# One ScalarE copy taken from behind the key silus to ahead of them, in the delta stage of a four-layer kernel on one core

## The edit

The call of `copy_gated(g - 2)` that stood in slot 14 of each period is taken out of the list of slots and stands in slot 13 instead, behind `copy_blocks` and ahead of the two silus of the query and key columns. The chunk is the same: slots 13 and 14 belong to one chunk `g`, and `turn_gated(g - 2)`, for which the copy waits, is in TensorE's slot 13 already. The other three calls stay in slots 2, 5 and 9.

```
@@ scalar engine, loop over slots @@
-                    if slot in (2, 5, 9, 14) and is_chunk(g - 2):
+                    if slot in (2, 5, 9) and is_chunk(g - 2):
                         copy_gated(g - 2)
...
                     if merge is not None and slot == 13:
                         copy_blocks(merge)
+                    if slot == 13 and is_chunk(g - 2):
+                        copy_gated(g - 2)
                     if front is not None:
```

## What the kernel has to compute

```
mixed = jax.nn.silu(jnp.sum(windows * conv_w[None, None], axis=2))
q, k, v = jnp.split(mixed, [KEY_DIM, 2 * KEY_DIM], axis=-1)
...
def step(state, inp):
    q_t, k_t, v_t, g_t, b_t = inp
    state = state * jnp.exp(g_t)[:, :, None, None]
    kv_mem = jnp.einsum('bhd,bhde->bhe', k_t, state)
    delta = (v_t - kv_mem) * b_t[:, :, None]
    state = state + jnp.einsum('bhd,bhe->bhde', k_t, delta)
    out_t = jnp.einsum('bhd,bhde->bhe', q_t, state)
...
core = norm_w * (core * rms_inv) * jax.nn.silu(z_heads)
return core.reshape(Bx, Tx, VALUE_DIM) @ w_out
```

## Baseline

| | us |
|---|---|
| median of 3 runs | 3851.72 |
| lowest and highest | 3851.08, 3855.5 |
| the profiled execution | 3852.4 |
| its span, first to last instruction | 3850.5 |
| TensorE busy in the span | 3585.6 (93%) |
| VectorE, ScalarE, GpSimd busy | 2884.1, 2310.9, 1948.8 |
| one period, between the waits of slot 15 at 2358.28 and 2394.14 | 35.86 |
| from the first to the last period with a full load (1400 to 3600 us): TensorE busy | 2113.7 of 2200 |

### Profiler output for the unedited kernel

The page is one execution under the profiler, slowest core; times in us unless marked ns, Lnnn a source line. Parts: engine busy times, 40 slices in busy tenths (PEclk is TensorE's granted clock), DMA queues, the critical chain, the costliest instruction groups (busy, mean ns, idle before and its releaser), DMA issues. The chain is left out here.

```text
span 3850.5 us, 69510 instructions
## 1 busy us (share of the span) xinstructions
PE 3585.6 (93%) x22926; PEld 2257.6 (59%) x22926; DVE 2884.1 (75%) x6989; ACT 2310.9 (60%) x6075; POOL 1948.8 (51%) x4645
## 2 busy tenths in 40 slices
PE   7999999998897689999999999999999999999789
PEld 3233323324554467777777777777777777777545
DVE  6888888883325478888888888888888888888633
ACT  2266666675133566677677677667667667666420
POOL 2000000001304387777777777777777777777310
PEclk9699999998798799999999999999999999999989
DMA  3100000000632011111111111111111111111100
GB/s 112 54 18 17 17 18 18 9 1 8 238 94 85 16 23 40 30 34 39 30 39 34 30 40 33 30 40 33 30 41 32 30 41 33 29 41 24 44 6 17
DMA packets 271636, 148.70 MB, mean 39 GB/s; under 512 B 222385, under 2 KB 251058, under 8 KB 270002
## 3 DMA queue, kind: packets, MB, share of 16 engines
q1 hardware_dynamic: 268210, 135.88, 13.2%
q0 software_dynamic: 3072, 8.39, 0.7%
HBM read 102.30 MB, written 41.68 MB: 37 GB/s over the span
## 5 line engine op out<-in xcount | busy, mean ns | idle before, releaser
L1916 POOL TENSOR_TENSOR dl_blocks_tmp<-dl_blocks_l,dl_blocks_x 128x60 f32<-128x60 f32 (+24 forms) x1984 | 734.6, 370 | 334.4 <-DMA dl_blocks_l<-lm_dram 193.7
L1921 POOL TENSOR_TENSOR dl_blocks_x<-dl_blocks_x,dl_blocks_tmp 128x60 f32<-128x60 f32 (+24 forms) x1984 | 707.3, 357 | 155.5
L540 DVE TENSOR_REDUCE part_max<-mx 128x1 f32<-128x512 f32 x1024 | 637.0, 683 | 83.3 <-PE mx L396 83.2
L472 ACT ACTIVATE normed_t<-sc 128x1024 f32<-128x1024 f32 x512 | 496.3, 1021 | 224.2 <-PE sc L409 223.9
L2103 DVE SCALAR_TENSOR_TENSOR dl_conv<-dl_raw,dl_weights,dl_conv 128x512 f32<-128x512 f32 x768 | 574.7, 776 | 14.6 <-ACT dl_conv L1813 3.9
L1583 PE MATMUL prep<-normed_t,dl_weights 128*128 128x512 f32 x1024 | 485.2, 597 | 5.3 <-ACT dl_conv L1813 4.3
L1762 ACT ACTIVATE dl_q_state<-rec_a,t_neg_decay 128x128 f32<-128x128 f32 x512 | 160.0, 364 | 399.3 <-DVE dl_r L2003 399.3
L396 PE MATMUL mx<-k_t,q_t 96*128 96x512 bf16 x1024 | 375.7, 402 | 16.0 <-DVE part_max L540 8.8
L377 POOL TENSOR_TENSOR v_staged<-v,v_bias 128x256 f32<-128x256 f32 x16 | 11.5, 721 | 694.8 <-PE o_ps L421 694.7
L1688 PE MATMUL gate_y_ps<-dl_w_out,dl_gated_t 128*128 128x256 f32 x1024 | 282.6, 398 | 77.4 <-ACT dl_gated_t L1768 77.4
L409 PE MATMUL sc<-q_t,k_t 99*128 99x512 bf16 x1024 | 306.0, 381 | 0.6
(11 more groups left out here) (290 smaller groups left out, 7730.6 us busy)
## 6 DMA issues: line engine op xcount, KB each, us to landing
dl_blocks_l<-lm_dram SPq DMA_DIRECT2D x256, 128.0 KB, 2.6
dl_weights<-in_w_delta SPq DMA_DIRECT2D x16, 776.0 KB, 4.4
lm_dram<-dl_lm SPq DMA_DIRECT2D x256, 32.0 KB, 1.7
xs_dram<-dl_blocks_x SPq DMA_DIRECT2D x256, 32.0 KB, 2.0
dl_inverse_t<-xs_dram SPq DMA_DIRECT2D x256, 32.0 KB, 1.8
qk_dram<-k_t SPq DMA_DIRECT2D x16, 384.0 KB, 2.6
k_t<-qk_dram SPq DMA_DIRECT2D x96, 64.0 KB, 2.2
q_t<-qk_dram SPq DMA_DIRECT2D x96, 64.0 KB, 2.2
```

The costliest lines, as they stand in the source:

```text
L472: act.activation(probs[:, e % 2, u * 2 * BQ:(u + 1) * 2 * BQ], flat(sc[u][:, :, :]), ACT.Exp, scale=float(DH) ** -0.5).then_inc(s["exp_don ...
L540: dve.reduce_max(part_max[:, t % NT, x[2]:x[2] + 1], bank_of(x)[:, :], AX.X).then_inc(s["ring_read"], 1)
L1916: pool.tensor_tensor(out, L[:, 0:i, i].unsqueeze(1).broadcast_to([P, NM - c0, i]), Xs[:, c0:NM, i:i + 1].broadcast_to([P, NM - c0, i]), AL ...
L1921: pool.tensor_tensor(Xs[:, c0:NM, 0:i], Xs[:, c0:NM, 0:i], out, ALU.add).then_inc(s["solve_step"], 1)
```

## Measured

The edit saved 1.1% of the run time.

The changed kernel took 3811.44 us in the median of 4 runs (3804.87 to 3816.66), the kernel before 3853.21 (4 runs, 3851.08 to 3855.5). The ratio is 0.9891, with a 95% interval of 0.9873 to 0.9908. In a second session, with more runs of the kernel before (21, median 3846.3), the changed one took 3813.75 and the ratio was 0.9919 (0.9906 to 0.9931). The forecast was 35 us less; the two sessions gave 42 and 33.

The account below looks back on a forecast made before the run. TensorE's 1.27 us wait for ScalarE's copy in each period was taken as the bound, with VectorE able to use 0.66: 60 x 0.66 = 39.6, less 4.4 for late landings, 35.2 us, so 3816 us; range 3798 to 3837.

Parts of the forecast that it names:

- (a): TensorE, slot 15: its 1.27 us wait for ScalarE's copy goes whole, with 1.2 us to spare.
- (b): ScalarE behind the moved copy: key silus end at 2394.09 instead of 2393.82; 0.6 us of cover before `turn_kq`, cost nothing.
- (c): ScalarE's second `silu_z` before L1546: its results come no earlier, the edge is even; a tenth or two lost is hidden.
- (e): VectorE's L2003, slot 4: uses 0.66 of TensorE's 1.27; TensorE gives back 0.61 in slot 5; period 0.66 shorter.
- (d): GpSimd's root comes no earlier, so VectorE's `gate` of slot 2 stays, its wait growing from 0.57 to some 1.8.
- (f): Ring of landing, root, `gate`, L2003, `lower`: shorter by 0.66, within GpSimd's 2.97 wait; slot 8 has 0.22 more than needed.
- (g): Blocks land late for GpSimd in 11 of 59 periods, no longer swallowed at L2003: 0.4 each, 4.4 us.
- The sum: Whole kernel: 60 x 0.66 = 39.6, less 4.4 for late landings, gives 35.2 us.
- A: Rival: TensorE's whole wait is won, 60 x 1.27 = 76 us, 3775, needing GpSimd's root 0.6 earlier; chance 0.09.
- B: Rival: every period gets a late landing at 0.4, gain 16 us, 3836; chance 0.10 with what lies up to the forecast.
- C: Rival: another equally long wait replaces the removed one, nothing won, 3850 to 3852; chance 0.06 with the single collision.
- D: Rival: slower, GpSimd rows between landing and root collide with VectorE instructions; two per period give 3879; chance 0.03.

## Looking back

### Why the prediction was right, point by point

- **(a), the copy's wait goes whole**: right. It was 1.34, not 1.27, since the modelled end of L1618 hides 0.07. 1.2 us to spare was forecast, 1.17 measured.
- **(b), the key silus cost nothing**: right. TensorE has no wait at L1533 in the view of the waits after. The silus end 3.84 behind the start of the block copies, 0.27 more than the 3.57 of the earlier trace rows, as forecast.
- **(c), the edge at `silu_z`**: called even, with a tenth or two possible and hidden by (e). It was 0.23, and hidden: removing it changed nothing (3813.5 against 3813.75 in another session; ratios 0.9908 and 0.9919, with intervals that overlap).
- **(d) and (e), `gate` stays with GpSimd's root and VectorE can use 0.66**: right. The `gate` waited 1.92 (some 1.8 forecast), L2005 had no wait left, the period fell by 0.66. Only the wait at L1661 was smaller, 0.44 by the starts and 0.29 in the row where "about 0.6" stood, since 0.23 went at `silu_z`, the copy's wait was 0.07 longer than the row of before said, and the row counts from a modelled end. The runs with GpSimd's list lengthened and with its roots moved up, in the kernels before and after, show that this is the cause and not only a sum that fits.
- **(f), the ring closes, and slot 8 holds barely**: right. L2005 of slot 8 kept 0.16 of wait (0.22 forecast), and the run with one root early shows what happens once slot 6 holds the convolutions back.
- **(g), the late landings**: right in kind, too small. 4.4 us stood in the sum, 11 periods at 0.4. The profile after has 10 periods of 35.6 to 35.7 and 3 of 36.4, against the usual 35.20: 10 x 0.4 + 3 x 1.2 = 7.6 us. The landings that are a whole microsecond late were not thought of, and they do not stand in the trace of before. One of them:

```profile
2752.60 0.25 POOL L1918 TENSOR_TENSOR dl_blocks_tmp<-dl_blocks_l,dl_blocks_x 128x31 f32<-128x31 f32 x1 [3.27 <-DMA dl_blocks_l<-lm_dram]
2777.29 0.71 PE L1661 MATMUL rec_b<-dl_r,dl_inverse 128*128 128x128 f32 x4 [1.45 <-DVE dl_r L2005]
```

  TensorE waits 1.45 in place of 0.29: the lateness goes through to it.

- **The sum**: 35.2 forecast; the two sessions measured 42 and 33. In the two profiled executions the copy of `t_unit` on GpSimd, once in each period, says how much of it lies in the stage (first of before, then of after: count, ns min/median/max, start of the first to start of the last):

```profile
L1928 POOL COPY dl_blocks_x<-t_unit x64: 387/396/398, 1304.0 to 3560.0; 128x256 f32<-128x256 f32 x64
```

```profile
L1930 POOL COPY dl_blocks_x<-t_unit x64: 386/397/401, 1299.2 to 3524.9; 128x256 f32<-128x256 f32 x64
```

  The periods take 2256.0 and 2225.7 us, 30.3 less. Of this 31.2 lies in the 60 full periods, and the first three, while the pipeline fills, take 0.9 more. The forecast without its late landings, 39.6, less the 7.6 measured for them, is 32.0; late landings cost the kernel before nothing in sum, as its 8 periods of 36.2 to 36.3 are made up by 8 of 35.4 to 35.5. So the mechanism gives 30 to 32 us. The profiled spans differ by 35.8, which is all but the forecast, but this closeness is partly luck: (g) was 3.2 too small, and 4.8 of the difference lie ahead of the stage, where the change does nothing. There the profile of before is the latest of all: the first copy starts at 1304.0 in it and at 1284.6 to 1299.2 in the others. The 42 of the first session holds chance of the same kind (its four runs of before have a median of 3853.21, those of the later sessions 3846.3, 3848.12 and 3845.8); the 33 of the second is what the mechanism gives, within 1 to 3 us.

Of the rivals, A needed GpSimd to come earlier by itself, and it didn't: the wait of the `gate` shows it. B was at work in the 13 periods above and no others. C would have left the time as it was, and the ratio's interval ends at 0.9931. D did not occur in this change: the longest GpSimd row of the block inversion is 0.88 after and 0.89 before.

### What to carry to other kernels

In this pipeline of engines that wait for each other, the wait on the busiest engine was worth no more than the smallest room of the engines that follow it on the ring back to it. One kernel shows this, in ten variants; in others it is a thing to look for. That room can be read from the trace of before: it is the idle time of the next engine where it waits for the one to be sped up, here 0.69 at L2003. When a gain stops short like this, look for a small step that stands late in another engine's list without need: two roots of 0.7 us moved up by a few rows were worth as much as the change itself, and nothing without it.

### What was not expected of the hardware

- GpSimd rows of 0.25 us took up to 1.97, and one of 0.30 took 2.03, beside VectorE's convolutions of 0.74, longer than any one of them: the row of 1.91 above ends at 2383.57, 0.11 behind a pair of convolutions that ran back to back (2382.06 to 2383.46), though by the profile it had started 0.40 before them. In the kernels before and after, rows beside the same convolutions took at most 0.9. The Trainium skill (SBUF — State Buffer, "SBUF: two separate sides") has the loser of the shared port pair wait for the winner's whole instruction; here it waited for more than one. In the usual periods GpSimd's first row behind a landing starts up to 0.4 behind the first convolution in the kernels before and after, and 0.7 to 1.5 ahead of it with one root early. These 1 to 2 us of distance go with the two patterns, and with 56 us of the kernel's time. Where between them the one turns into the other was not tried, nor why GpSimd does not get in between two convolutions.
- The landing of `dl_blocks_l` takes 7.2 us from the first issue of `blocks_out` in the usual period, before and after. It took over 0.4 us longer in 11 of the 60 full periods before (0.78 at most) and in 13 after (three of them 1.0 to 1.24); 16 of these 24 stand in pairs of neighbouring periods, the pairs mostly seven or eight periods apart. In nearly all of them the delay is there before the blocks are fetched back: `blocks_in` is issued 3.4 to 4.4 us behind the first `blocks_out` where 3.1 is usual. In most, the queue's four `blocks_out` transfers took longer to issue, as the one before at 2230.16 with 2.49 us where 1.81 is usual; in two of the three longest ones after (1683.89 and 1967.09) they took 1.81, and landed later. The cause stays open.
